# Routing eight token tiles in groups of 3, 3 and 2 instead of four groups of 2

## What was changed

There are three groups, of tiles 0 to 2, 3 to 5, and 6 and 7. A group is chosen six and placed seven steps behind its last tile. The scatters ahead of the roots become six at k = 10 in place of 3, 1, 3 and 4 in three steps. The first two attentions are added in step 4, and the last steps are written out by hand in VectorE's and ScalarE's orders. The group sums after the first go to another PSUM bank. `pages_by` is not edited; with the new groups it gives 27 pages for tiles 0 to 2, 39 for tiles 3 to 5 and 47 for tiles 6 and 7.

```diff
-    H2, GT = J // 2, 2 * B
+    H2, GT = J // 2, 3 * B
-    GROUPS = ((0, 2), (2, 2), (4, 2), (6, 2))
+    GROUPS = ((0, 3), (3, 3), (6, 2))
-    CHOOSE, PLACE = 5, 6
+    CHOOSE, PLACE = 6, 7
-    AHEAD_OF_ROOTS, BETWEEN_ROOTS = {8: 3, 9: 3, 10: 4}, {8: 1}
+    AHEAD_OF_ROOTS, BETWEEN_ROOTS = {10: 6}, {}
...
+    def PS(g): return bank[5][:, D:D + E] if g == 0 else bank[0][:, 0:E]
+    def CNT(g): return bank[5][:, D + E:D + 2 * E] if g == 0 else bank[0][:, E:2 * E]
...
-        for k in range(END + 1):
-            if 0 <= k - 3 < J:
+        for k in range(J + 1):
+            if H2 <= k:
                 key_argument(k - 3)
                 weighted_value(k - 3)
-            if 0 <= k - 4 < J:
-                modulated(k - 4)
             if k == 3:
                 finish_rows(0)
-            if 0 <= k - 3 < J:
+            if k - PLACE in LAST:
+                place(LAST.index(k - PLACE))
+            if k - CHOOSE in LAST:
+                choose(LAST.index(k - CHOOSE))
+            if 0 <= k - 3:
                 scan(k - 3)
-            if 0 <= k - 1 < J:
+            if 0 <= k - 1:
                 moments_of_mixed(k - 1)
...
             if k == 2:
                 normalized(3)
+                key_argument(0)
+                weighted_value(0)
             if k == 3:
                 output_weights()
-            if 0 <= k - 3 < J:
+            if k == H2:
+                add_attention(0)
+                constants()
+                add_attention(1)
+            if k == H2 + 1:
+                modulated(0)
+            if H2 < k < J:
+                modulated(k - 4)
                 add_attention(k - 3)
-            if k == H2:
-                constants()
-            if k - PLACE in LAST:
-                place(LAST.index(k - PLACE))
-            if k - CHOOSE in LAST:
-                choose(LAST.index(k - CHOOSE))
+        add_attention(J - 3)
+        key_argument(J - 2)
+        modulated(J - 4)
+        weighted_value(J - 2)
+        place(0)
+        scan(J - 2)
+        modulated(J - 3)
+        key_argument(J - 1)
+        add_attention(J - 2)
+        weighted_value(J - 1)
+        scan(J - 1)
+        modulated(J - 2)
+        choose(1)
+        add_attention(J - 1)
+        place(1)
+        modulated(J - 1)
+        choose(2)
+        place(2)
         make_table()
...
         def positions(g):
             s = g % 2
             if g == 0:
                 pe.wait_ge(ready, 4)
+                pe.wait_ge(attn_used.sem, attn_used.now(LAST[0] + CHOOSE - 3))
...
+            if k == H2:
+                repeat_shifts()
...
+            if k == H2:
+                attention(0)
+            if H2 < k and k - 5 < J:
                 router(k - 5)
-            if 0 <= k - 3 < J and k != 3:
+            if H2 < k and k - 3 < J:
                 attention(k - 3)
-            if 0 <= k - 4 < J:
-                turn_h(k - 4)
             if 0 <= k - 2 < J:
                 key_value(k - 2)
-            if k == 3:
-                repeat_shifts()
-                attention(k - 3)
+            if k == H2:
+                attention(1)
+            if k - CHOOSE in LAST and k > J + 1:
+                positions(LAST.index(k - CHOOSE))
+            if H2 < k and k - 4 < J:
+                turn_h(k - 4)
```

More of the change, by code:

```diff
@@ L403, in LG @@
     def LG(g): return of_group(bank[7], g)
-    PS, CNT, TAB = bank[5][:, D:D + E], bank[5][:, D + E:D + 2 * E], bank[7][0:2, 384:384 + P]
+    TAB = bank[7][0:2, 384:384 + P]
     def over_tiles(ap, n=GT): return ap.unsqueeze(1).to_broadcast([P, n, E])
@@ L685, in new_pages @@
             v.wait_ge(counts.sem, counts.now(g))
-            step(nc.vector.tensor_scalar(m["pages"][:], CNT, (P - 1) / 2, ROUND_TO_P, ALU.add, ALU.add))
+            step(nc.vector.tensor_scalar(m["pages"][:], CNT(g), (P - 1) / 2, ROUND_TO_P, ALU.add, ALU.add))
             nc.vector.tensor_scalar(limit[1 - s][:], m["pages"][:], ROUND_TO_P, None, ALU.subtract)
@@ L702, in place @@
             within = m["within"][s][:, 0:n]
-            step(nc.vector.tensor_tensor(within, m["earlier"][s][:, 0:n], over_tiles(PS, n), ALU.add))
+            step(nc.vector.tensor_tensor(within, m["earlier"][s][:, 0:n], over_tiles(PS(g), n), ALU.add))
             v.sem_inc(position_in.sem, 1)
@@ L861, in scalar @@
         nc.scalar.activation(lay0["decay"][:], m["dec_raw"][:], ACT.Exp).then_inc(exps, 1)
-        for k in range(END + 1):
-            if 0 <= k - 3 < J:
+        for k in range(J + 1):
+            if 1 <= k - 3 < J:
                 key_tanh(k - 3)
                 key_exp(k - 3)
+            if k == H2 + 1:
+                turned_h(0)
             if k == 0:
                 features(0)
+            if k == H2:
+                keep_wide(range(B, 2 * B))
             if 0 <= k - 2 < J:
                 mixed_features(k - 2)
+            if k == 2:
+                key_tanh(0)
+                key_exp(0)
             if k in (1, 2, 3):
@@ L873, in scalar @@
                 keep_wide(range(0, B))
-            if 0 <= k - 4 < J:
+            if H2 + 1 < k < J:
                 turned_h(k - 4)
+            if k == H2 + 1:
+                turned_h(1)
             if 0 <= k - 1 < J:
@@ L879, in scalar @@
                 copy_rows(0, (k - 1,))
-            if k == 3:
-                keep_wide(range(B, 2 * B))
             if k - CHOOSE in LAST:
                 lead_of(LAST.index(k - CHOOSE))
+        key_tanh(J - 2)
+        key_exp(J - 2)
+        turned_h(J - 4)
+        mixed_features(J - 1)
+        key_tanh(J - 1)
+        turned_h(J - 3)
+        key_exp(J - 1)
+        turned_h(J - 2)
+        lead_of(1)
+        turned_h(J - 1)
+        lead_of(2)
         copy_rows(1)
@@ L1040, in positions @@
             pe.wait_ge(counted.sem, counted.now(g))
-            nc.tensor.matmul(PS, m["before"][:], m["group_sum"][s][:], start=True, stop=False)
-            nc.tensor.matmul(PS, m["ones"][:], m["base"][s][:], start=False, stop=True).then_inc(position.sem, 1)
-            nc.tensor.matmul(CNT, m["ones"][:], m["base"][1 - s][:], start=True, stop=True).then_inc(counts.sem, 1)
+            nc.tensor.matmul(PS(g), m["before"][:], m["group_sum"][s][:], start=True, stop=False)
+            nc.tensor.matmul(PS(g), m["ones"][:], m["base"][s][:], start=False, stop=True).then_inc(position.sem, 1)
+            nc.tensor.matmul(CNT(g), m["ones"][:], m["base"][1 - s][:], start=True, stop=True).then_inc(counts.sem, 1)
         pe.wait_ge(silu, 1)
@@ L1058, in tensor @@
                 turn_x(k)
+            if k == H2 + 1:
+                turn_h(0)
             if 0 <= k - 2 < J:
@@ L1064, in tensor @@
                 repeat_gates()
-            if k - PLACE in LAST:
-                positions(LAST.index(k - PLACE))
-            if 0 <= k - 5 < J:
+            if k == H2:
+                attention(0)
+            if H2 < k and k - 5 < J:
                 router(k - 5)
-            if 0 <= k - 3 < J and k != 3:
+            if H2 < k and k - 3 < J:
                 attention(k - 3)
-            if 0 <= k - 4 < J:
-                turn_h(k - 4)
             if 0 <= k - 2 < J:
                 key_value(k - 2)
-            if k == 3:
-                repeat_shifts()
-                attention(k - 3)
+            if k == H2:
+                attention(1)
[3 more added lines that the diff above has]
+                turn_h(k - 4)
+            if k - CHOOSE in LAST and k <= J + 1:
+                positions(LAST.index(k - CHOOSE))
             if k in (1, 2):
```

## The computation

```python
h = _layernorm(x) * (1 + ca) + sa
x = x + ga * _L0_attn_ref(h, ...)            # state = state * w + wkv_t, along the tokens
h = _layernorm(x) * (1 + cb) + sb
x = x + gb * _L0_ffn_ref(h, router_w, gate_w, up_w, down_w)

def _L0_ffn_ref(x, ...):
    scores = jnp.einsum('btd,de->bte', x, router_w)
    probs = jax.nn.softmax(scores, axis=-1)
    routing_weights, routing_idx = jax.lax.top_k(probs, 2)
    routing_weights = routing_weights / jnp.sum(routing_weights, axis=-1, keepdims=True)
    ...
    h = _silu(g) * u                          # of each expert
    return jnp.einsum('ebtd,bte->btd', expert_out, combine)
```

## Where the time went without the edit

| what | value |
|---|---|
| time, median of 3 runs | 615.64 us (612.9 to 616.12) |
| profiled execution: its time, its span | 614.86 us, 612.9 us |
| PE, DVE, ACT, POOL busy, share of the span | 90%, 62%, 43%, 47% |
| slot_in by POOL L499 (scatters) | 32 issues, 996 ns mean, 31.9 us |
| ret_y by POOL L1671 (gathers) | 32 issues, 1032 ns mean, 33.0 us; from issue to landing 3.0 us median |
| chain that ended last | PE 74%, DVE 11%, issue 5%, ACT 4%, POOL 3% |

### Profiler output for the unedited kernel

The page is one execution under the profiler, slowest core; times in us unless marked ns, Lnnn a source line. Parts: engine busy times, 40 slices in busy tenths (PEclk is TensorE's granted clock), DMA queues, the critical chain, the costliest instruction groups (busy, mean ns, idle before and its releaser), DMA issues.

```text
span 612.9 us, 10047 instructions
## 1 busy us (share of the span) xinstructions
PE 551.0 (90%) x3360; PEld 468.7 (76%) x3360; DVE 381.6 (62%) x1058; ACT 261.5 (43%) x609; POOL 288.5 (47%) x353
## 2 busy tenths in 40 slices
PE   2879867547999999999999999989999999999996
PEld 2657756416878878888888888868888888888885
DVE  3647886732453656887887887645566686565532
ACT  1463331104766655455455444534444343333331
POOL 1312263670004768889889574424334334334322
PEclk9998986566999999999999999989999999999998
DMA  8959811224677641311221211011010200010011
GB/s 244 268 149 313 271 44 52 78 99 125 167 212 204 186 142 38 87 56 33 87 50 29 59 44 17 1 35 27 18 26 6 44 0 2 1 35 9 27 36 34
DMA packets 81234, 51.39 MB, mean 84 GB/s; under 512 B 52384, under 2 KB 77216, under 8 KB 81056
## 3 DMA queue, kind: packets, MB, share of 16 engines
q1 hardware_dynamic: 76496, 41.59, 24.9%
q0 software_dynamic: 3072, 8.39, 4.5%
q10 hardware_dynamic: 1616, 0.78, 0.8%
HBM read 32.12 MB, written 18.61 MB: 83 GB/s over the span
## 4 chain that ended last, share of the span: by engine, by line
PE 74%; DVE 11%; issue 5%; ACT 4%; POOL 3%; DMA 1%; ACTq 1%; POOLq 0%; DVEq 0%; SPq 0%
PE bank L109 44%; PE bank L1111 6%; PE bank L2066 5%; PE bank L1124 3%; PE bank L2063 3%; POOL slot_in L499 2%; PE bank L2052 2%; PE bank L1099 2%; PE bank L2019 2%; PE bank L973 1%; PE bank L1539 1%; PE bank L2044 1%; PE bank L1118 1%; PE bank L1105 1%; DVE front_centred L647 1%
## 5 line engine op out<-in xcount | busy, mean ns | idle before, releaser
L1334 POOL TENSOR_TENSOR mlp_h_lo<-mlp_hid,mlp_h_hi 128x512 fp32r<-128x512 f32 (+1 forms) x48 | 63.9, 1331 | 127.0 <-ACT mlp_h_hi L1507 127.0
L1671 POOL DMA_INDIRECT ret_y<-slot_out,slot x32 | 33.0, 1032 | 59.2 <-DMA slot_out<-front_yout 51.4
L1507 ACT CAST mlp_h_hi<-mlp_hid 128x512 fp32r<-128x512 f32 (+1 forms) x48 | 29.8, 620 | 47.7 <-DVE mlp_hid L1408 27.4
L1410 DVE SCALAR_TENSOR_TENSOR mlp_hid<-bank,mlp_s_in,mlp_sil 128x512 f32<-128x512 f32 (+1 forms) x24 | 18.0, 752 | 42.4 <-ACT mlp_sil L1499 42.4
L1111 PE MATMUL bank<-w_exp,front_e_f 128*128 x188 | 41.9, 347 | 0.2
L773 DVE TENSOR_TENSOR front_e_hid<-front_e_silu,bank 128x96 f32<-128x96 f32 x47 | 11.9, 254 | 48.0 <-ACT front_e_silu L896 46.8
L499 POOL DMA_INDIRECT slot_in<-front_h,slot x32 | 31.9, 996 | 13.9 <-issue 8.6
L109 PE MATMUL bank<-w_qkvg_hi,ret_f_hi 128*128 128x512 f32 x96 | 38.2, 398 | 0.0
L1408 DVE TENSOR_TENSOR mlp_hid<-mlp_sil,bank 128x512 f32<-128x512 f32 (+1 forms) x24 | 16.5, 687 | 34.7 <-ACT mlp_sil L1499 34.6
L109 PE MATMUL bank<-w_qkvg_hi,ret_f_lo 128*128 128x512 f32 x96 | 37.5, 391 | 0.0
L109 PE MATMUL bank<-w_qkvg_lo,ret_f_hi 128*128 128x512 f32 x96 | 37.4, 389 | 0.0
(11 more groups left out here) (279 smaller groups left out, 1686.4 us busy)
## 6 DMA issues: line engine op xcount, KB each, us to landing
slot_in<-front_zeros SPq DMA_DIRECT2D x1, 6016.0 KB, 20.4
front_xin<-slot_in SPq DMA_DIRECT2D x47, 128.0 KB, 2.5
slot_out<-front_yout SPq DMA_DIRECT2D x47, 128.0 KB, 2.1
ret_rope<-in_rope SPq DMA_DIRECT2D x8, 512.0 KB
x<-in_x SPq DMA_DIRECT2D x8, 256.0 KB, 8.3
out<-x SPq DMA_DIRECT2D x8, 256.0 KB, 2.3
w_exp<-in_w_gate SPq DMA_DIRECT2D x8, 192.0 KB, 4.2
w_exp<-in_w_up SPq DMA_DIRECT2D x8, 192.0 KB, 4.3
```

Source lines behind the costliest of these rows:

```text
L1334: nc.gpsimd.tensor_tensor(m["h"][1][part, j, :], m["hid"][g % 2][part, :], f32(m["h"][0][part, j, :]), ALU.subtract).then_inc(h_lo.sem, 1)
L1410: nc.vector.scalar_tensor_tensor(hid, up, m["s_in"][part, 1, j:j + 1], sil, ALU.mult, ALU.mult).then_inc(prod.sem, 1)
L1507: nc.scalar.copy(m["h"][0][hidden(j), j, :], m["hid"][g % 2][hidden(j), :]).then_inc(h_hi.sem, 1)
L1671: nc.gpsimd.indirect_dma_start(y_of(t)[:, k, b, :], None, slot_out[0:passed.pages_by(t) * P, :], bass.IndirectOffsetOnAxis(ap=keep["slot"] ...
```

## A guess before measuring

The prediction took the opening to end with GpSimd's last scatter, timed by VectorE through tile 6's root; 615.6 - 3.5 (scatters earlier) + 2 (TensorE stall on tile 0's gather) = 614 us, range 609.5 to 618.5.

## On the chip

New time over old: 1.0257, so slower.

The changed kernel takes 631.67 us, median of 4 runs (630.35 to 631.84), against 615.88 us for the kernel before beside it: the ratio is 1.0257, with a 95% interval of 1.0215 to 1.0299. It is 15.8 us slower. The profiled execution took 630.35 us, with a span of 628.5 us (before: 614.86 and 612.9).

The account below looks back on a forecast made before the run.

Parts of the forecast that it names:

- The rule for the end of the scatters: GpSimd's opening: the scatters end about 43 us after tile 6's root, with break-even at a root of about 94 us.
- the root of tile 6: GpSimd's opening, timed by VectorE: forecast near 90.5 us instead of 98.47, ending the scatters about 3.5 us earlier.
- one choosing pass: VectorE ahead of tile 6's root: one of two passes choosing slots falls away, saving 2.95 us.
- two waits of about 3.5 us on TensorE: VectorE in the opening: adding attention later avoids most of 3.52 us, and about as much again after 90 us.
- price for the wider passes: VectorE ahead of tile 6's root: wider passes give back an estimated 1.3 us.
- The first wait: VectorE waiting on TensorE in the opening: most of its 3.52 us avoided by adding attention later.
- The second wait: VectorE's similar wait after 90 us, blamed on the choosing pass ahead of the value product: about as much saved.
- Tile 0's gather: Expert loop: waiting for 27 pages, not 23, it lands at about 202 us, stalling VectorE 2 to 3, TensorE about 2.
- The strongest slower case: Opening and expert loop: mutual waits stay, root near 95 us, both early gathers stall the loop 4 us; time 620 us.

## Afterwards

### Why the prediction was wrong

**What the time came from.** The change makes the kernel 15.8 us slower (ratio 1.0257), and the main cause is the opening: the last of the 32 scatters that must land before the expert loop starts is issued at 147.86 us in place of 136.21, 11.65 us later. Two things make that. GpSimd's layer-norm root of tile 6 came 7.03 us later; 4.2 of these came back when TensorE, in step 5 of the opening, no longer transposed h of tile 0 (the modulated input of router and experts) ahead of the rest of its step, where it had stood 3.22 us for it. And all scatters were held behind that root, which makes the other 4.6 us; with five let go ahead of it, the last one came 3.5 us earlier. A further 4.1 us were lost in the expert loop, where VectorE stood 3.72 us for a gather that now waits for 27 stored pages in place of 23. With that transpose moved behind the key and value product alone the kernel took 624.79 us; with five scatters let go ahead of the root alone, 625.49; with VectorE's use of the gathered rows moved later alone, 627.08; with all three, 619.13, within 0.7% of the kernel before. The new groups with the scatters held behind the root, in the old order of work, took 624.13 us, so neither the groups nor the new order explain the loss alone.

**The rule for the end of the scatters was right.** The prediction said that they end about 43 us after the root of tile 6; they ended at 148.82, 43.3 us after 105.50. It counted 1.26 us for each. The last 26 start 1.29 us apart (115.52 to 147.86, 25 steps). The Trainium skill, page "Perfetto Trace Analysis", section "GPSIMD Engine Instruction", advises timing GpSimd's instructions by the spacing of their starts and not by their reported duration; the trace agrees, as an issue is shown with 0.96 us.

**The step that failed was the root of tile 6.** It was forecast near 90.5 us, and came at 105.50. The forecast added up VectorE's work, took one choosing pass off it, and struck out two waits of about 3.5 us on TensorE. Its price for the wider passes held: over six tile rows in place of four, choosing took 1.0 us more (3.95 for 2.95) and placing 0.3 more, the 1.3 us forecast. What failed was the overlap of VectorE with TensorE: new waits came in place of those struck out.

- The first wait did go. Without the wait of 3.52 us at the first attention, the root of mixed tile 4 (GpSimd's layer-norm root of the tile after TensorE's mixing) came 3.7 us earlier. But the prediction didn't follow TensorE's own list, which was reordered too. In step 5 it has the transpose of h of tile 0 ahead of the turn of the mixed tile, the attention and the key and value product, while VectorE writes that h only behind the scan and the moments of the step. TensorE stood 1.88 and then 3.22 us, and the root of mixed tile 5 came 3.5 us late: the whole gain was spent in one step, and as much again. With the transpose moved behind the product that root came 4.1 us earlier.
- The clock made the stretch longer. Behind these waits the granted clock was 0.50 (1.2 GHz) from 60 to 65 us, where before it was 1.00, and the router's eight matmuls took 1.89 us in place of 0.96. The Trainium skill, page "TensorE: Matmul & The Clock Gate", section "What's actually happening", says that a clock gate passes fewer pulses when TensorE was less busy before; the trace agrees, as the clock fell in the stretch from 55 to 60 us (0.61 on average), in which TensorE was busy for 1.78 of 5 us.
- The second wait was not removed but replaced. In the kernel before it was 3.29 us, ahead of the attention of tile 6:

```profile
96.42 0.75 DVE L635 TENSOR_TENSOR x<-x,bank 128x256 f32<-128x256 f32 x2 [3.29 <-PE bank L1012]
```

Placing the first group now stands ahead of the scan of tile 6 on VectorE, and an argument of tile 7 ahead of the attention of tile 6. VectorE's timeline of the changed kernel:

```profile
95.26 0.17 DVE L688 TENSOR_SCALAR front_pages<-bank 128x16 f32<-128x16 f32 x1 [2.10 <-PE bank L1087]
...
98.92 0.17 DVE L715 CAST slot<-slot_value 128x12 uint32<-128x12 f32 x1
...
99.15 0.47 DVE L630 TENSOR_TENSOR_SCAN front_states<-decay,front_states,bank 128x128 f32<-128x128 f32 x1
...
103.25 0.29 DVE L617 SCALAR_TENSOR_TENSOR front_karg<-front_kth,neg_u 128x128 f32<-128x128 f32 x1 [1.94 <-ACT front_kth L853]
103.46 0.75 DVE L637 TENSOR_TENSOR x<-x,bank 128x256 f32<-128x256 f32 x2
```

VectorE waits 2.10 us for the group's sums (95.26), places until 99.1, and only then scans tile 6 (99.15); it waits 1.94 us for tile 7's key (103.25), which TensorE makes after tile 6's attention, and adds that attention only at 103.46. From the root of mixed tile 7 (88.20 us, 2.8 later than before) to that of tile 6 it took 17.3 us in place of 13.1. Moving the placing behind the attention was not tried; that it costs the rest of the delay is read from this trace alone.

**Tile 0's gather was the right mechanism with too small a size.** The prediction saw that three tiles a group raise the bound from 23 to 27 pages, that the rows would land after VectorE wants them in step 34, and put 2 us on TensorE for it. VectorE waited 3.72 us and the loop grew by 4.1. The bound itself cost less than forecast: the gather started 53.8 us after the loop's first turn in place of 47.8, 5.9 us later and not 6.8 (which, added to 188.60, would be 195.4 and not the 195.2 of the prediction). What was too small was the landing: the fourth part was issued at 210.09 and VectorE's wait for it ended at 214.41, 4.3 us later, where the forecast counted 3. On TensorE, priced at 2 us, the clock took part as well: it stood 2.75 us, and the gate and up product of the next page took 1.64 us in place of 0.81. Moving VectorE's weighing of the gathered rows later took 2.7 us off the loop.

**The strongest slower case was named but priced at 620 us.** It let VectorE and TensorE wait on each other as before, with the root at 95 us. Its 4 us in the loop came true, though from one gather and not from two. New waits in the opening were not in it. A root at 105.5 alone, by the same rule, adds 10.5 us to that case.

### What to carry to other kernels

When the order of an in-order engine's list is changed, walk each engine's list against the moment at which the other engines write its inputs: one early instruction whose input comes late holds everything behind it, and adding up the work of the busiest engine doesn't show that. A coarser group saves passes, but its first result comes later and its readers must wait for more: follow both ends, the stage that feeds on the first group and the one that waits for the last page. And don't put a long row of issues behind the last of some roots on one queue, when its input is ready earlier.

### What the runs showed of the hardware

Short waits on TensorE cost more than their length here: after waits of 1.88 and 3.22 us the granted clock was 0.50 from 60 to 65 us, with eight matmuls at 1.89 us for 0.96. With the transpose of h moved back, so that of the two only a wait of 1.87 us was left, the clock was still 0.68 from 55 to 60 us and the key and value product took 2.08 us, but it was 0.98 in the next 5 us. And after a single wait of 2.75 us in the expert loop four matmuls took 1.64 us for 0.81. In the kernel with the weighing of tile 0 moved to step 37 and that of tile 1 to step 39, one gather took 5.7 us from issue to landing, where the median of all 32 is 3.0. The last gather for tile 1 was issued at 214.49 us there and VectorE went on at 220.26, so it is most likely that one, and a step that looked late enough met a wait of 2.83 us.
